# Router and first shared-expert chunks merged into one stage, part of a record list scattered earlier

### What does this kernel compute?

```python
def _L0_ffn_ref(x, Wr, W1s, b1s, W2s, b2s, W1p, b1p, W2p, b2p):
    shared = gelu(x @ W1s + b1s) @ W2s + b2s                       # every node, 256 -> 1024 -> 256
    rw = softmax(x @ Wr)                                           # 8 experts
    topw, topi = top_k(rw, 2)
    topw = topw / sum(topw)
    ...                                                            # each node through its two experts
    return shared + routed

xn = layernorm(x)
x = x + _L0_gnn_ref(xn, ...) + _L0_mix_ref(xn, ...)
x = x + _L0_ffn_ref(layernorm(x), ...)                             # the block that is changed
xn = layernorm(x)
x = x + _L1_gnn_ref(xn, edge_index, edge_attr_2, ...) + _L1_mix_ref(xn, ...)
x = x + _L1_ffn_ref(layernorm(x), ...)
```

### What does the change do?

Five edits, all in this block:

- In `norm_stage`, where the rows are kept (`rows` is `c.XN`), VectorE writes each tile once, into `c.XN`, and TensorE transposes from there. The ring of four and VectorE's wait for it go.
- The router's stage and the first shared chunks are one stage. TensorE does the logits (now in bank 6), the first chunk's first layer, the two sums of picks (banks 6 and 7), the first chunk's second layer and the two other chunks; the loop of three chunks is written out. Tile 2 waits until VectorE has read the sums, since it writes their bank.
- `top2_gates` is split: `top2_picks` finds the two experts without waiting for the exponential, and `weigh` makes the gates later. VectorE's order becomes picks, sums, slots, `c.routed`, the first five shared tiles, the list `group_expert`, the gates, and the ten other tiles. Eight scans (L1370) no longer wait one for another.
- SP loads the first group's weights in this stage, when the list stands, and no longer at the head of the next.
- POOL scatters 48 of the 391 columns of `e1` ahead of the nodes, and waits for their landing; the other 343 follow the nodes as before.

Its core as a diff:

```diff
         for t in range(T):
-            k = t % ring
-            if t >= ring:
+            if rows is None and t >= ring:
                 dve.wait_ge(turned, t - ring + 1)
-            dve.tensor_scalar(xn[:, k, :], X[:, t, :], mv[:, t, 0:1], scale[:, t:t + 1], ALU.subtract, ALU.mult)\
+            dve.tensor_scalar(row_of(t), X[:, t, :], mv[:, t, 0:1], scale[:, t:t + 1], ALU.subtract, ALU.mult)\
                 .then_inc(normed, 1)
-            if rows is not None:
-                dve.tensor_scalar(rows[:, t, :], X[:, t, :], mv[:, t, 0:1], scale[:, t:t + 1], ALU.subtract, ALU.mult)
...
         if turn == 0:
             ch.then(dve.tensor_tensor(gates, logits, wide(top), ALU.subtract))
             dve.sem_inc(to_exp, 1)
-            dve.wait_ge(exped, 1)
...
+    def weigh(exped):
+        dve.wait_ge(exped, 1)
+        ch.then(dve.tensor_tensor(gates, gates, sel[:], ALU.mult))
...
+        dve.sem_inc(c.routed, 1)
+        dve.wait_ge(biases, 32)
+        for tile in range(CHUNK_TILES):
+            add(tile)
...
+        dve.sem_inc(listed, 1)
+        weigh(exped)
...
+        for tile in range(CHUNK_TILES, nt):
+            add(tile)
...
     def _(sp):
         sp.dma_start(wr[:], c.a["router0_w"].rearrange("(k p) n -> p k n", p=P)).then_inc(loaded, 16)
+        sp.wait_ge(listed, 1)
+        private.load(sp, 0, 0)
...
+        for i in range(SHARED_FIRST):
+            for f in range(FC):
+                if i * FC + f >= 2:
+                    pe.wait_ge(h_done, i * FC + f - 1)
...
+            if i == 0:
+                pe.wait_ge(picked, 1)
+                sel = mask[0][:].rearrange("p t e -> p (t e)")
+                pe.matmul(total, c.ones[:, 0:P], sel, start=True, stop=True)
+                pe.matmul(earlier, c.before[:], sel, start=True, stop=True).then_inc(ranked, 1)
+            for t in range(CHUNK_TILES):
+                tile = i * CHUNK_TILES + t
+                if tile == 2:
+                    pe.wait_ge(sums_read, 1)
+                if tile >= 4:
+                    pe.wait_ge(y_done, tile - 3)
...
+SCATTERED_FIRST = 48
...
-        load_weights(0, 0)
         sp.wait_ge(c.sent_all, 1)
         load_rows(0, 0)
...
+                    scatter_records(c, block, s, e1, 0, SCATTERED_FIRST)
                     send_nodes0(c, block, s)
-                    scatter_records(c, block, s, e1)
+                    scatter_records(c, block, s, e1, SCATTERED_FIRST)
                     fetch_outputs0(c, block, s)
...
                     for stage in (lambda st, m: norm_stage(c, block, st, "1", m, False, c.XN),
-                                  lambda st, m: router0_stage(c, block, st, m),
-                                  lambda st, m: shared(st, m, (0, SHARED_FIRST), None),
-                                  lambda st, m: private_experts_stage(c, block, st, m),
+                                  lambda st, m: router0_stage(c, block, st, w_shared, w_private, m),
+                                  lambda st, m: private_experts_stage(c, block, st, w_private, m),
                                   lambda st, m: shared(st, m, (SHARED_FIRST, CHUNKS), add_fetched0(c))):
```

More of the change, by code:

```diff
@@ L809, in norm_stage @@
     ring = 4
[L810 removed]
+    xn = c.sb(ctx, f"xn_{name}", [P, ring, D]) if rows is None else None
+    row_of = lambda t: xn[:, t % ring, :] if rows is None else rows[:, t, :]
     ps = [c.bank[:, k, 0:KD * P].rearrange("p (h n) -> p h n", h=KD) for k in range(ring)]
@@ L1267, in top2_gates, with top2_picks @@
 def top2_gates(c, dve, ch, ctx, name, logits, n, gates, to_exp, exped):
+    sel, pick, weigh = top2_picks(c, dve, ch, ctx, name, logits, n, gates, to_exp)
+    weigh(exped)
+    return sel, pick
+def top2_picks(c, dve, ch, ctx, name, logits, n, gates, to_exp):
     s = [P, T, n]
@@ L1350, in router0_stage @@
     of = c.sb(ctx, "expert_of", [1, GROUPS0])
-    loaded, ready, to_exp, exped, step, picked, ranked = (
-        c.sem(ctx, f"router_{k}") for k in ("loaded", "logits", "shifted", "exped", "step", "picked", "counted"))
+    chosen, second = (c.sb(ctx, f"{k}_pick", s3) for k in ("either", "second"))
+    hid = c.sb(ctx, "hidden_shared", [P, FC, 2, HALF_CHUNK])
+    part = c.sb(ctx, "shared_out", [P, D])
+    loaded, ready, to_exp, exped, step, picked, ranked, sums_read, listed = (
+        c.sem(ctx, f"router_{k}") for k in ("loaded", "logits", "shifted", "exped", "step", "picked", "counted",
+                                            "sums_read", "listed"))
+    h_ready, h_done, y_ready, y_done, biased = (
+        c.sem(ctx, f"shared_{k}") for k in ("hidden_ready", "hidden_gelu", "out_ready", "out_added", "out_biased"))
     met = c.met
     mask = [None]
+    logits, total, earlier = (c.bank[:, b, lo:lo + T * n] for b, lo in ((6, 0), (6, T * n), (7, 0)))
+    by_tile = lambda x: x.rearrange("p (t e) -> p t e", e=n)
     @block.vector
@@ L1416, in _ @@
             for k in range(KD):
[L1417 removed]
+                mm = pe.matmul(logits[:, t * n:(t + 1) * n], c.xT[:, k, t * P:(t + 1) * P], wr[:, k, :],
                                start=k == 0, stop=k == KD - 1)
         mm.then_inc(ready, 1)
[L1421 to L1424 removed]
+        pe.wait_ge(shared_in[0], 32)
+        for i in range(SHARED_FIRST):
+            for f in range(FC):
+                if i * FC + f >= 2:
+                    pe.wait_ge(h_done, i * FC + f - 1)
+                for half in range(2):
+                    lo = i * CHUNK + half * HALF_CHUNK
+                    for k in range(KD):
+                        mm = pe.matmul(c.bank[:, 2 * (f % 2) + half, 0:HALF_CHUNK], w1[:, 0, k, f * P:(f + 1) * P],
+                                       c.xT[:, k, lo:lo + HALF_CHUNK], start=k == 0, stop=k == KD - 1)
+                mm.then_inc(h_ready, 1)
+            if i == 0:
[9 more added lines that the diff above has]
+                    pe.wait_ge(y_done, tile - 3)
+                for f in range(FC):
+                    if t == 0:
+                        pe.wait_ge(h_done, i * FC + f + 1)
+                    mm = pe.matmul(c.bank[:, 4 + tile % 4, 0:D],
+                                   hid[:, f, :, :].rearrange("p a n -> p (a n)")[:, t * P:(t + 1) * P],
+                                   w2[:, 0, f, :], start=f == 0, stop=f == FC - 1)
+                mm.then_inc(y_ready, 1)
         meet(pe, met, met_n)
@@ L1488, in private_experts_stage @@
     y = c.sb(ctx, "slot_out", [P, 2, SUB, D])
-    weights_in = [c.sem(ctx, f"weights_in_{k}") for k in range(2)]
     rows_in = [c.sem(ctx, f"slot_rows_in_{k}") for k in range(2)]
@@ L1518, in step @@
                 sp.wait_ge(y_done, i * (2 * SUB) + (b * SUB + 2))
-                load_weights(g + 1, 1 - b)
+                weights.load(sp, g + 1, 1 - b)
             if not tail:
```

122 lines of the change are left out of this document (72 added, 50 removed).

### What does the profiler show before the change?

One profiled execution on the slowest core, in us unless ns is written; L12 is line 12 of the kernel. 1 busy time (PEld: TensorE's weight loads), 2 busy tenths in 40 slices (PEclk: granted clock), 3 DMA queues, 4 the chain that ended last, 5 costly groups with the idle time before them and its releaser, 6 DMA issues. The chain is left out here.

```text
span 3192.6 us, 35999 instructions
## 1 busy us (share of the span) xinstructions
PE 2176.8 (68%) x9610; PEld 1611.4 (50%) x9611; DVE 1712.2 (54%) x4546; ACT 1053.7 (33%) x2867; POOL 2317.1 (73%) x4104
## 2 busy tenths in 40 slices
PE   0283461177777756989999984976667655999930
PEld 0162351044344425878888863554444444777720
DVE  7746897166678873101111043668888883232337
ACT  0121352065555521122222212216566541343310
POOL 2888888578888842887777872878888832888870
PEclk9986555578888866989999996987887776999965
DMA  1110000433333330156666522222222251111101
GB/s 59 18 42 2 6 3 2 173 91 105 105 104 103 103 80 32 52 175 205 192 192 198 154 83 79 57 44 51 50 50 51 52 22 38 19 33 29 20 13 41
DMA packets 173603, 233.48 MB, mean 73 GB/s; under 512 B 59898, under 2 KB 136828, under 8 KB 172412
## 3 DMA queue, kind: packets, MB, share of 16 engines
q0 software_dynamic: 73664, 103.00, 15.0%
q1 hardware_dynamic: 98332, 119.57, 11.9%
q10 hardware_dynamic: 1440, 9.06, 0.7%
HBM read 192.44 MB, written 39.04 MB: 73 GB/s over the span
## 5 line engine op out<-in xcount | busy, mean ns | idle before, releaser
L786 POOL DMA_INDIRECT slots_gnn<-rec_gnn,slot_row_gnn x782 | 785.2, 1004 | 239.0 <-issue 148.6
L2016 POOL DMA_INDIRECT arena<-table,slot_gnn x440 | 465.5, 1058 | 162.1 <-issue 84.1
L1144 POOL DMA_INDIRECT rows_gnn<-support,slot_gnn x416 | 400.9, 964 | 106.4 <-issue 58.4
L1189 PE MATMUL banks<-rows_gnn,one_hot 128*128 128x256 f32 x832 | 312.0, 486 | 222.0 <-DMA rows_gnn<-support,slot_gnn 217.4
L1189 PEld LDWEIGHTS banks<-rows_gnn,one_hot 128*128 128x128 f32 x832 | 159.6, 228 | 352.6 <-DMA rows_gnn<-support,slot_gnn 214.4
L2103 PE MATMUL banks<-weighted,one_hot 128*128 128x260 f32 x880 | 284.1, 481 | 56.5 <-ACT weighted L2078 55.5
L2463 POOL DMA_INDIRECT source_rows<-table_g,source_router x256 | 262.7, 1026 | 51.4 <-issue 42.1
L764 POOL MEMSET idle<- 128x1 bf16 x2044 | 254.7, 125 | 0.8
L2103 PEld LDWEIGHTS banks<-weighted,one_hot 128*128 128x128 f32 x880 | 195.5, 234 | 114.9 <-issue 81.8
L1590 ACT ACTIVATE hidden_private<-banks,b_private 128x256 f32<-128x256 f32 x256 | 121.2, 473 | 362.7 <-PE banks L1558 362.7
L1558 PE MATMUL banks<-slot_xT,w_private 128*128 128x256 f32 x1024 | 229.2, 383 | 1.0 <-DVE slot_xT L1603 1.0
(11 more groups left out here) (492 smaller groups left out, 3808.2 us busy)
## 6 DMA issues: line engine op xcount, KB each, us to landing
w_private<-in_w1p SPq DMA_DIRECT2D x32, 1024.0 KB
w_private<-in_w2p SPq DMA_DIRECT2D x32, 1024.0 KB
slots_gnn<-rec_gnn,slot_row_gnn POOLq DMA_INDIRECT x782
slot_x<-zero_rows ACTq DMA_DIRECT2D x8, 1024.0 KB, 20.6
slot_rows<-slot_x SPq DMA_DIRECT2D x32, 256.0 KB
slot_y<-slot_out SPq DMA_DIRECT2D x32, 256.0 KB
arena<-table,slot_gnn POOLq DMA_INDIRECT x440
rows_gnn<-support,slot_gnn POOLq DMA_INDIRECT x416, 2.8
```

Source lines behind the costliest of these rows:

```text
L786: pool.indirect_dma_start(e.slots, bass.IndirectOffsetOnAxis(e.rows[:, j:j + 1], 0), e.rec[:, j, :], None)\
L1144: pool.indirect_dma_start(e.rows_in[:, k, :], None, table, bass.IndirectOffsetOnAxis(row, 0))\
L1189: mm = pe.matmul(bank_of(k // per), hot[:, k, :], e.rows_in[:, k, :], start=k % per == 0, stop=k % per == per - 1)
L2016: pool.indirect_dma_start(c.raw[:, t % RAW_RING, :], None, c.table1, bass.IndirectOffsetOnAxis(row, 0))\
```

### How long did it take before?

| | us |
|---|---|
| Median of the three runs shown | 3193.21 (3189.69 to 3198.11) |
| The profiled execution, its own time | 3194.32 |
| Its span, first to last instruction | 3192.6 |
| PE busy | 2176.8 |
| DVE busy | 1712.2 |
| ACT busy | 1053.7 |
| POOL busy | 2317.1 |

### What did the forecast say?

POOL's record columns were taken to bound the kernel, 14.5 us behind TensorE's chain, which becomes the later one; savings of 7.1 + 23.3 + 8.5 + 4.6 = 43.5 us off 3194.3 gave 3150, range 3139 to 3165.

### Did it help?

Run time went down by 1.6%.

The changed kernel takes **3145.6 us** (median of 4, 3141.3 to 3145.9) against 3194.0 us (median of 4, 3189.7 to 3198.1) for the kernel before on the same chip: the ratio is 0.9843, 95% interval 0.9827 to 0.9859. The prediction was 3150, and its range, 3139 to 3165, held the time. The profiled execution of after took 3145.9 us, its span 3144.1; profile against profile the change brings 48.4 us, where the sum had 43.5. Most of the difference sits in one term, the tail, which is the time from TensorE's last result to the next block.

The account below looks back on a forecast made before the run.

Parts of the forecast that it names:

- the tail: Block's end: fetch starts with the last shared chunks, block ends with TensorE's last result plus VectorE's additions; -4.6 us.
- the sum: Whole block: the forecast's savings 7.1 + 23.3 + 8.5 + 4.6 = 43.5 us, taken off the profiled 3194.3.
- Which chain bounds: Ahead of the fetch: POOL, 14.5 us later before, ends at 1781; TensorE's chain, at 1795, is late next by 14 us.
- rival (b): Records behind the nodes: POOL stays the later one if 343 columns take 1.39 us or more each; 3160, chance 0.10.
- Early columns: POOL ahead of the nodes: 48 columns cost 64.8 us in 95.8 idle us, plus 0 to 4.5 us beside VectorE.
- Rival (d): Early columns starve beside VectorE, at some 3.2 us each the nodes start 85 us late; 3222, chance 0.05.
- part 1: 48 columns ahead of the nodes; by the skill's lock figures they would lose 119 us, which the forecast did not adopt.
- LayerNorm: Block's normalising pass: rows written once, 25 VectorE instructions go, 16.67 us become 9.60; -7.1 us.
- One stage: Router and first shared chunks: TensorE's 24.0 us idle after the logits goes, ranking matmuls add 0.7; -23.3 us.
- rival (a): Router: the logits run at the higher clock and save 10.7 us; 3139, chance 0.12.
- (c): First shared chunk stays at the lower clock and the ranking waits behind it, 15 us; 3165, chance 0.06.
- First weights: Pause ahead of the routed experts: weights issued some 65 us ahead of use, gap 13.0 to 4.5 us; -8.5 us.

Follow-up runs that it names:

- GpSimd made the last: The changed kernel with GpSimd waiting for VectorE's last addition and writing one element behind it at the block's end; median 3142.8 us, block 4.4 us longer.
- rows early: The changed kernel with the first two groups' rows loaded in the merged stage as soon as the nodes have landed; 3133.9 us, block 688.2 us.

### Why the forecast came out as it did, step by step

- **Which chain bounds.** Right, and the core of it: POOL was the later one, becomes the earlier one, and TensorE's chain is late next. All columns behind the nodes, and 24 or 80 ahead, each break it in the way worked out. POOL's spare time was 8 us, not 14: the 343 columns took 473 us from the first start to the last landing, not 466, as the issue of one went from 76.9 / 391 = 0.197 us to 74.2 / 343 = 0.216 us. That is rival (b) by half its way. Why the issue took longer stays open: from one start to the next a column took 1.35 to 1.40 us in these fourteen traces, without an order by the edits.
- **Early columns.** Right: 23 of the 48 ran beside an instruction of VectorE and took 954 to 1057 ns, the 25 others 954 to 962; together they took 60.6 us where 64.8 were worked out. Counted from the block's first transfer the nodes came 0.75 us sooner than worked out, since the eight scans, which no longer wait one for another, took 0.88 us in place of 1.90, a term that the forecast left out. Rival (d) does not show; nor does a loss of the size that part 1 estimated from the Trainium skill's exclusive lock (SBUF — State Buffer, "Who interferes with whom"): no early column took longer than 1057 ns, and LayerNorm's 25 instructions take 8.17 us beside them. The section limits the lock to some forms of VectorE's instructions; whether those of this stretch take it, no run here shows.
- **LayerNorm.** -8.0 against -7.1; writing twice costs 7.97 us at the place.
- **One stage.** -22.5 against -23.3. The ranking took 0.67 us (0.7 assumed); the rest is the first layer, 20.24 us where 19.2 was taken over from the earlier trace rows, with a granted clock of 0.72 in its first 10 us. The logits stayed at 0.50, so rival (a) is out, and the clock rose within the layer, so is (c).
- **First weights.** -8.9 against -8.5; loading them late costs 8.7. The first group's clock, counted as 0, gave 0.5.
- **The tail** is the term that was mis-sized: -10.2 against -4.6. The step that failed is "the block ends with TensorE: behind its last result VectorE has ..., 1909.5 against 1914.1". The end after is right (VectorE at 1871.2, 3.9 us after TensorE's last result at 1867.33, 3.8 worked out); the end before wasn't VectorE's. The block ended with GpSimd's drain at 1920.1. The early columns alone show it (5.56 us from TensorE's last result to the next block, with the rest as before), and so does the trace of GpSimd made the last (+4.5 us of idle time at the meeting). The forecast was 4.4 us too long, and it was not luck that it came so near: the other terms of the sum missed by at most 0.9 us each.

### What carries over to other kernels?

Take the end of a block from the row after it: a long idle time of the next block's first instruction (7.39 us against 1.77 here) says that this engine's last useful instruction didn't close the block. Which engine did, the releaser in the row doesn't say; the queues' own closing records do. Where two chains meet, parts that shorten the earlier one are worth nothing until the later one is short enough (10.8 for one part, nothing that can be measured for the three others, 49.8 for all); size the part that is moved between them (24, 48, 80) from both sides. Read the granted clock of the rows behind a pause too: here the same group took 8.75 to 12.1 us, and no run shows how much of that the pause decides.

### What did the runs show of the hardware?

- **GpSimd's closing drain** ended 4.45 to 11.8 us after its last instruction at the five block ends of these kernels, and in one trace 4.72 us after it with its last gather issued 8 us before. It lengthens the block when GpSimd closes it: by 6.0 us in before, hidden in after.
- **The granted clock of the same rows differs from run to run**: the logits took 19.5 to 21.5 us at 0.50 to 0.56, the first shared layer 19.0 to 20.3 us at 0.71 to 0.85 in its first 10 us, the first routed group with its transposes 8.75 us at 1.00 to 12.1 us at 0.67. That is up to 2.8 us of a block in rows that the edit doesn't touch (rows early); a difference of that size has to be read from the row, not from the total.
- **The activation table's load can wait with its instruction**: in after it begins only when TensorE's first result is there (2.42 us of idle time ahead of it), takes 1.28 us, and the Gelu follows 0.02 us later. In before the load of the table ended 2.96 us ahead of the Gelu, while TensorE worked on the first slice. The Trainium skill (ScalarE: Activation LUTs, "What ACT_TABLE_LOAD costs") gives 1283 ns, which the row confirms, and a further 1380 ns of drain, which this trace does not show. ScalarE's timeline of after, then of before:

```profile
1223.33 0.37 ACT L1492 ACTIVATE gates<-gates 128x200 f32<-128x200 f32 x1 [23.72 <-DVEq L1288]
1226.11 1.28 ACT L1499 ACT_TABLE_LOAD   x1 [2.42 <-PE banks L1465]
1227.41 0.79 ACT L1499 ACTIVATE hidden_shared<-banks,b 128x640 f32<-128x640 f32 x1
```

```profile
1251.97 1.28 ACT L1711 ACT_TABLE_LOAD   x1 [21.89 <-SPq L93]
1256.22 0.79 ACT L1711 ACTIVATE hidden<-banks,b 128x640 f32<-128x640 f32 x1 [2.96 <-PE banks L1686]
```
